# Second attention of a four-layer language-model tower as a static pipeline, in one phase with the expert layer's end

## The chip, the cores and the metric

One core of a Trainium2 chip runs the whole program. The metric is the device time of one execution in microseconds; times of before are the median of three executions. Names of engines are those of the profile: PE (matrix engine), DVE (vector), ACT (scalar), POOL (GpSimd), SP (here it only issues transfers).

## The reference

4096 tokens (64 sequences of 64) of width 256 pass an embedding and four layers, each added to its input. Cut to its core:

```python
h = L0_tok_W[x] + L0_tok_b
h = h + attn0(layernorm(h))      # 16 heads with relative positions
h = h + experts0(layernorm(h))   # 8 experts of 128, best 2 of each token, and 2 shared
h = h + attn1(layernorm(h))      # 2 heads of 128, causal, rotary on a half of each head
h = h + block1(h)                # 8 query heads, 2 key heads, then 8 experts of 896, best 2

def attn1(x):                    # per sequence of 64
    q, k, v = (x @ w for w in (wq, wk, wv))
    q, k = fractional_rope(q) / sqrt(128), fractional_rope(k) / sqrt(128)
    p = softmax(causal(q @ k.T))
    return concat_heads(p @ v) @ wo
```

All weights of block1 are quantised to 4 bits in groups of 128 on the fly (`qgroup`), and so are its keys and values: scale and base from the largest and smallest of a group, then `(clip(round(w / scale) + base, 0, 15) - base) * scale`.

## The kernel before

The tokens are 32 tiles of 128 rows; `core.h` keeps all of them in SBUF. The program runs in phases, each a function with one instruction stream per engine, and ends each with `core.end_phase()`, a barrier of all engines. The streams are in order; semaphores written by hand (`done`, `full`, `out`, `free`, `dma`) tie them. Eight PSUM banks are given to jobs round robin (`ring`); `full` is "written by PE", `out` "drained", `free` "may be written again".

**ffn0** does three things in a row. Eight chunks of four tiles: norm, router, shared experts, and scattering of the rows to their experts. Then 39 tiles of 256 routed rows through their expert. Then, for each of the 32 tiles, two indirect DMAs on POOL (L1515) gather its two expert rows into one of four slots `yg`, and DVE adds them to h (L1698). Between these, in all three, stand pieces of `ExpertWeights` (`ew`), which quantises the last layer's weights: 24 thirds of an expert (j), each third in steps of six pieces (`sub`): DVE takes extremes and scales, ACT scales and rounds 14 blocks of 128x128 (L981), POOL clips nine of them (L989) and DVE five, DVE scales them back (L1005), PE turns them in four jobs (L1016) over banks 6 and 7, ACT and DVE write the high and low half to `ew_turned`, SP stores each expert (L913). The last seven steps of six pieces stand in the gather part (`gathered_steps`).

**attn1** loads its weights (SP), clears the expert rows in memory by six transfers of 1664 KB (L1879), splits the weights into f16 high and low parts (ACT, then DVE), and runs a hardware loop over eight chunks of four tiles (`Fori`). In a chunk every engine does one piece for all four tiles before the next piece: DVE norms (L161 to L171), PE turns x, projects q, k (512 columns) and v (256) in six passes each (high and low parts, L219 to L221), ACT drains (L1921, L1925), POOL makes the rotation products (L1893, L1896, L1899), DVE adds them (L1957), PE turns q and k (L2012), ACT drains, PE makes scores (L2018), DVE scales, masks and takes the maximum (L1961, L1966), ACT the exponentials (L1933), DVE the reciprocal of the sum (L1969), POOL the probabilities (L1904), PE turns them (L2026) and multiplies by v (L2032), ACT and DVE split the result (L1938, L1977), PE projects it, DVE adds it to h (L1982). At the chunk's end all engines wait for each other (`ends`).

**block1** is a static pipeline already. Its `step(t)` does pieces of tiles t-2 to t+3. The part that matters here is the quantising of a tile's keys and values on DVE, after the drain on ACT (L2373):

```python
v.tensor_tensor(x, x, by, ALU.mult).then_inc(d_quant.sem, 1)                       # L2458
v.scalar_tensor_tensor(x, x, ROUND, lo, ALU.add, ALU.max).then_inc(d_quant.sem, 1) # L2461
v.scalar_tensor_tensor(x, x, ROUND, hi, ALU.subtract, ALU.min)                     # L2463
```

Before it DVE adds the rotated parts of the next tile (L2491), takes extremes, makes the scales (the inverse at L2441) and adds the epsilon to a sum of squares (L2508), for which POOL waits at L2333; POOL goes on with the rotation products (L2314, L2318) that L2491 adds. After it come the norm's rows (L2513), the split of x (L2517) and the maxima (L2468). ACT's copies of turned queries and keys are L2369.

Of the kernel before, what the change touches and what calls it, by code (L numbers as in the profile page):

```python
# [5 lines left out]
F32 = mybir.dt.float32  # L6
F16 = mybir.dt.float16
# [219 lines left out]
def attn0(core, a):  # L227
# [10 lines left out]
    with ExitStack() as ctx:  # L238
# [142 lines left out]
        with nc.Block() as block:  # L381
# [147 lines left out]
            def _(dve):  # L529
                nc.vector.memset(core.h[:, TILES:TILES + U, :], 0.0)  # L530
# [756 lines left out]
def ffn0(core, a):  # L1287
# [4 lines left out]
    E, R, HD, S = 10, 8, 128, 2  # L1292
    XC = 4
    LOADS, YO, GATHERS = 4, 4, 4
    with ExitStack() as ctx:
# [29 lines left out]
        rul = sb("f0_routed_ul", [P, 3, MT], F16)  # L1325
        top = TopTwo(core, "f0", sb)
# [18 lines left out]
        first_gathered = 2 * CHUNKS + 6  # L1345
        gathered = [(first_gathered + n // ew.SUBS, n % ew.SUBS) for n in range((ew.STEPS - first_gathered) * ew.SUBS)]

        def gathered_steps(t):
            return gathered[t * len(gathered) // TILES:(t + 1) * len(gathered) // TILES]
# [7 lines left out]
        for i in range(-2, MTILES + 1):  # L1357
            order += [(n, t) for n, t in (("rx", i + 2), ("rp", i + 1), ("ry", i - 1)) if 0 <= t < MTILES]
        bk = Banks(core, ring(order, range(6)) + ew.plan((6, 7)))
# [26 lines left out]
        s_hr = Stage(core, "f0_h_routed_added", 2)  # L1386

# [3 lines left out]
        def flat3(x):  # L1391
            return x.rearrange("p e n -> p (e n)")

# [21 lines left out]
        with nc.Block() as block:  # L1415
            @block.sync
            def _(sp):
# [31 lines left out]
                for i in range(-3, MTILES + 2):  # L1449
# [12 lines left out]
                    if 0 <= i < 36 and i % ew.SUBS == 0:  # L1462
                        weights(routed_step(i)[0])
                for t in range(MTILES - YO, MTILES):
                    dma(sp, d_yo, t, YO)
                for j in range(first_gathered, ew.STEPS + 2):
# [7 lines left out]
            def _(pool):  # L1474
# [3 lines left out]
                def rstd(c):  # L1478
                    ts = slice(c * U, (c + 1) * U)
# [31 lines left out]
                for t in range(TILES):  # L1511
                    if t >= GATHERS:
                        done(pool, s_hr, t - GATHERS, 1)
                    for i in range(2):
                        pool.indirect_dma_start(out=yg[:, t % GATHERS, i, :], out_offset=None, in_=a["rows_out"],  # L1515
                                                in_offset=bass.IndirectOffsetOnAxis(ap=pl.packed[:, t, i:i + 1], axis=0))\
# [1665 lines left out]
```

## Time and profile before

| | us |
|---|---|
| median of three (2576.81, 2587.61, 2587.56) | 2587.56 |
| the profiled execution, device time | 2582.96 |
| its span in the trace | 2581.2 |
| ffn0, gather part | 884 to 1018 |
| attn1 with its entry | 1018 to 1247 |
| last attention (block1's loop) | about 1320 to 1810 |

Busy over the span: PE 1739.1 us (67%), DVE 1538.9 (60%), POOL 1391.2 (54%), ACT 1209.2 (47%). No engine bounds the kernel as a whole, so the shares of the page say little of a change; the stages do. A row of the windows gives, for a stretch, each engine's busy us with its number of instructions, the clock granted to PE (1.00 is 2.4 GHz, 0.50 is 1.2 GHz) and what the DMA engines moved. A row of a group gives busy us and mean ns of one, then the idle time of the engine just before these instructions and what ended it. In a timeline, [0.37 <-POOL ...] means that the engine sat idle for 0.37 us until that instruction of POOL was done.

### The profile page before, as it was taken

The numbers are of one execution on the slowest core, as the hardware profiler recorded it, in microseconds if no ns is written. First come the engines' busy times: TensorE is split into PE (matmuls) and PEld (weight loads), VectorE is DVE, ScalarE is ACT, GpSimd is POOL, SyncE is SP. The second block draws the span as 40 slices with busy tenths as digits, with TensorE's granted clock in tenths as the row PEclk, the third lists the DMA queues.
The fourth block names the chain that finished last, engine by engine and source line by source line (L and its number), as shares of the span: only waits on it lengthen the run. The fifth ranks groups of instructions, "written<-read, shape, count | busy, mean of one in ns | idle before, by whom it ended". The sixth has DMA issues, their size and how long they took to land. (4 is left out here: it accounts for less than half of the span.)

```text
span 2581.2 us, 51630 instructions
## 1 busy us (share of the span) xinstructions
PE 1739.1 (67%) x16960; PEld 1328.4 (51%) x16961; DVE 1538.9 (60%) x3225; ACT 1209.2 (47%) x2930; POOL 1391.2 (54%) x1549
## 2 busy tenths in 40 slices
PE   3899981654557611788348888888306999999950
PEld 1566761333346511455225666666205888888840
DVE  3777762788956654566858888888402333333333
ACT  2667751466647631455335655565103444444420
POOL 5555562486735586343157877887272333333346
PEclk9999996767778755899679999999657999999985
DMA  4756533324356334300100000000226301111135
GB/s 117 210 159 165 165 85 109 113 71 147 130 190 203 125 97 150 153 0 0 41 7 1 1 1 1 1 1 1 88 104 248 119 33 41 41 41 36 38 124 152
DMA packets 145635, 226.24 MB, mean 88 GB/s; under 512 B 77760, under 2 KB 104640, under 8 KB 138176
## 3 DMA queue, kind: packets, MB, share of 16 engines
q1 hardware_dynamic: 120416, 165.87, 19.8%
q0 software_dynamic: 13824, 37.77, 4.6%
q10 hardware_dynamic: 11232, 20.45, 2.4%
q8 instruction: 99, 1.62, 0.3%
q14 instruction: 64, 0.52, 0.1%
HBM read 114.15 MB, written 109.90 MB: 87 GB/s over the span
## 5 line engine op out<-in xcount | busy, mean ns | idle before, releaser
L2821 POOL TENSOR_TENSOR ex_ul<-ex_u,ex_uh 128x256 f16<-128x256 f32 x273 | 182.8, 670 | 365.9 <-ACT ex_uh L2860 365.9
L2910 DVE SCALAR_TENSOR_TENSOR ex_u<-ex_silu,ex_scales,bank 128x256 f32<-128x256 f32 x273 | 131.1, 480 | 232.6 <-ACT ex_silu L2855 154.6
L989 POOL TENSOR_SCALAR ew_stage<-ew_stage,ew_lowest,ew_highest 128x128 f32<-128x128 f32 x216 | 188.5, 883 | 41.3 <-ACT ew_stage L981 31.3
L2860 ACT CAST ex_uh<-ex_u 128x256 f16<-128x256 f32 x273 | 110.5, 405 | 204.8 <-DVE ex_u L2910 193.4
L1016 PE MATMUL bank<-ident,ew_stage 128*128 128x128 f32 x336 | 73.6, 369 | 192.6 <-DVE ew_stage L1005 150.3
L219 PE MATMUL bank<-ex_weights,ex_uh 128*128 x546 | 149.0, 273 | 23.8 <-POOL ex_ul L2821 23.7
L1016 PEld LDWEIGHTS bank<-ident,ew_stage 128*128 128x128 f32 x336 | 53.3, 189 | 209.3 <-issue 155.5
L2855 ACT ACTIVATE ex_silu<-bank,ex_scales 128x256 f32<-128x256 f32 x273 | 129.0, 473 | 67.5 <-PE bank L221 65.3
L2974 PE MATMUL bank<-ex_xh,ex_weights 128*128 128x256 f16 x546 | 149.9, 274 | 7.9 <-SPq L2811 6.1
L2363 ACT ACTIVATE b_s<-bank,b_minus_max 128x128 f32<-128x128 f32 x256 | 92.0, 392 | 131.5 <-DVE b_minus_max L2468 131.5
L219 PE MATMUL bank<-ex_xh,ex_weights 128*128 128x256 f16 x546 | 149.6, 274 | 0.0
L2975 PE MATMUL bank<-ex_xl,ex_weights 128*128 128x256 f16 x546 | 149.6, 274 | 0.0
L220 PE MATMUL bank<-ex_xl,ex_weights 128*128 128x256 f16 x546 | 149.6, 274 | 0.0
L221 PE MATMUL bank<-ex_xh,ex_weights 128*128 128x256 f16 x546 | 149.5, 274 | 0.0
L220 PE MATMUL bank<-ex_weights,ex_uh 128*128 x546 | 149.0, 273 | 0.0
L221 PE MATMUL bank<-ex_weights,ex_ul 128*128 x546 | 148.8, 273 | 0.0
L2314 POOL TENSOR_TENSOR b_sin_part<-b_qkv,b_cos_sin 128x128 f32<-128x128 f32 (+1 forms) x128 | 130.1, 1036 | 25.2 <-ACT b_qkv L2373 22.7
L981 ACT ACTIVATE ew_stage<-ew_stage,ew_round,ew_inv_scale 128x128 f32<-128x128 f32 x336 | 137.3, 485 | 7.6 <-DVE ew_inv_scale L962 7.6
L436 POOL TENSOR_TENSOR a_s<-a_s,a_max 128x1024 f32<-128x1024 f32 x32 | 67.5, 2110 | 120.6 <-DVE a_max L569 120.6
L480 ACT COPY a_qr<-bank 128x512 f32<-128x512 f32 x128 | 74.3, 682 | 87.2 <-PE bank L668 87.2
L2318 POOL TENSOR_TENSOR b_qkv<-b_qkv,b_cos_sin 128x1024 f32<-128x1024 f32 x64 | 100.3, 1566 | 5.0
L2894 DVE TENSOR_TENSOR ex_xl<-bank,ex_xh 128x512 f16<-128x512 f32 x39 | 27.0, 692 | 126.8 <-ACT ex_xh L2846 126.8
(450 smaller groups left out, 6265.8 us busy)
## 6 DMA issues: line engine op xcount, KB each, us to landing
qr<-a_qr SPq DMA_DIRECT2D x32, 1024.0 KB, 4.5
ew_stage<-in_L_ffn_w SPq DMA_DIRECT2D x24, 896.0 KB, 6.8
wx<-ew_turned SPq DMA_DIRECT2D x8, 2240.0 KB, 10.3
ex_weights<-wx SPq DMA_DIRECT2D x8, 2240.0 KB, 9.2
a_srel<-qr SPq DMA_DIRECT2D x64, 256.0 KB, 4.7
f_xn<-routed_rows SPq DMA_DIRECT2D x39, 256.0 KB, 2.9
expert_rows_out<-f_silu_and_u SPq DMA_DIRECT2D x39, 256.0 KB, 2.1
expert_rows_in<-a_zero_rows SPq DMA_DIRECT2D x6, 1664.0 KB, 14.9
```

What stands on the lines that cost most here:

```text
L219: nc.tensor.matmul(out, a[0], b[0], start=start, stop=False)
L220: nc.tensor.matmul(out, a[0], b[1], start=False, stop=False)
L221: return nc.tensor.matmul(out, a[1], b[0], start=False, stop=stop)
L981: self.core.nc.scalar.activation(x, x, ACT.Identity, bias=self.magic[:, :], scale=self.col(self.inv, j)[:, g:g + 1])\
L989: self.core.nc.gpsimd.tensor_scalar(x, x, self.col(self.lo, j)[:, g:g + 1], self.col(self.hi, j)[:, g:g + 1], ALU.max, ALU.min).then_inc(s ...
L1016: last = self.core.nc.tensor.transpose(bk.tile(job)[:, n * P:(n + 1) * P], self.st[:, j % self.SLOTS, g, :], self.core.ident[:, :])
L2314: nc.gpsimd.tensor_tensor(sin[:, :, f, :], src[:, :, 1 - f, :], rot[:, 1, f * 64:(f + 1) * 64].unsqueeze(1).to_broadcast([P, n, 64]), ALU. ...
L2821: nc.gpsimd.tensor_tensor(ul[:, j % SL, :], uu[:, j % SL, :], uh[:, j % SL, :], ALU.subtract)\
L2855: nc.scalar.activation(sil[:, j % SL, :], bk.tile(("p", j))[:, 0:MT], ACT.Silu, scale=sc[:, j // FB, j % FB:j % FB + 1])\
L2910: nc.vector.scalar_tensor_tensor(uu[:, j % SL, :], sil[:, j % SL, :], sc[:, j // FB, FB + j % FB:FB + j % FB + 1], bk.tile(("p", j))[:, MT ...
L2974: nc.tensor.matmul(sums, wq, xh[:, i, kd, :], start=True, stop=False)
L2975: nc.tensor.matmul(sums, wq, xl[:, i, kd, :], start=False, stop=False)
```

## The change

`attn1` as a phase of its own is gone; `ffn0` becomes `ffn0_attn1`. Its third part is now one unrolled loop of 49 steps on each engine, from i = -9 to 39, in which each piece of work belongs to another tile: the gather of tile i+9, the adds of tile i+6 with its norm statistics, and the attention of tiles i+1 to i-7, then one piece of `ew`. The buffers of the attention lie over those that the expert layer no longer needs (so the order's rows name them `f_w13h`, `f_w2h`, `f_w2l`, `f_xh`). Its weights are loaded by SP while the last routed tiles run. The six transfers that cleared the expert rows become 39 of 256 KB at the end of SP's stream. The copy of the turned probabilities moves from DVE (L1973) to ACT, and the normalising of x from DVE (L171) to ACT.

The loops, cut to their order (waits, operands and the `live(t)` tests left out):

```python
# gpsimd
for i in range(a_first, a_last):
    t = i - 4        # waits for the reciprocal: sc = sc * rc
    ...              # every fourth step: rstd of a chunk
    t = i + 9        # two indirect DMAs, after the adds of t - 4
    t = i - 1        # waits for the q and k drain: three rotation products
    ew.gpsimd(pool, *later_step(i))
# vector
    t = i - 2        # waits for POOL's three products: rotation add
    t = i            # low part of x, after ACT's high part
    t = i - 3        # scores: scale and mask, maximum
    t = i - 4        # reciprocal
    t = i + 6        # gathered rows: two adds into h; norm statistics
    t = i - 6        # low part of the head outputs, after ACT's high part
    t = i - 7        # add into h
    ew.vector(dve, *later_step(i), bk)
# scalar
    t = i            # high part of x
    t = i - 2        # drain of turned q and k
    t = i - 5        # drain of turned probabilities
    t = i - 1        # drains of q and k, of v
    t = i - 3        # two exponentials, after the maximum
    t = i - 6        # high part of the head outputs
    t = i + 1        # normalised x
    ew.scalar(act, *later_step(i), bk)
# tensor
    # turn x(i); turn q, k(i-2); scores(i-3); turn probabilities(i-5);
    # project q, k and v(i-1); times v(i-6); project out(i-7)
    ew.tensor(pe, *later_step(i), bk)
```

SP's end, and the diff of the second edit:

```diff
 for j in range(first_later, ew.STEPS + 2):
     weights(j)
 sp.wait_ge(ew.s_small.sem, ew.s_small.value(E1 - 1, 11))
 sp.dma_start(a["scales"], ew.kept[:, :, :].rearrange("p e f -> p (e f)")).then_inc(ew.s_kept, 16)
+for t in range(MTILES):
+    sp.dma_start(a["rows_in"][t * MT:(t + 1) * MT, :].rearrange("(p b) d -> p (b d)", b=2), zero[:, :])\
+        .then_inc(cleared, 16)
+sp.wait_ge(cleared, 16 * MTILES)
 sp.wait_ge(ew.s_out, E1 * 16)
```

```diff
 # block1, scalar
 if f.real():
     scaled(f, "q1", flat2(qkv[:, f.k % U, 4:8, :]), rq[:, :])
+    after(act, d_small, f, 2)
+    for i in range(2 * KVH):
+        last = nc.scalar.activation(kv[:, f.k % 2, i, :], kv[:, f.k % 2, i, :], ACT.Copy,
+                                    scale=inv[:, f.k % 2, i:i + 1])
+    last.then_inc(d_quant_by.sem, 1)
 # block1, vector, digits
-    v.tensor_tensor(x, x, by, ALU.mult).then_inc(d_quant.sem, 1)
     after(dve, d_small, t, 6)
-    after(dve, d_quant, t, 0)
+    after(dve, d_quant_by, t)
     v.scalar_tensor_tensor(x, x, ROUND, lo, ALU.add, ALU.max).then_inc(d_quant.sem, 1)
```

A memset of four spare tiles of h at the program's start goes too.

POOL's stream before, at the end of the gather part and the start of the attention's loop (`f_silu_and_u` holds the gathered rows):

```order
L1515 DMA f_silu_and_u<-expert_rows_out,f_packed_slots 128x256 x2
L989 TENSOR_SCALAR ew_stage<-ew_stage,ew_lowest,ew_highest 128x128 x4
L1515 DMA f_silu_and_u<-expert_rows_out,f_packed_slots 128x256 x18
...
L1892 ISA
L1893 TENSOR_TENSOR a_sin_part<-a_qk,a_cos_sin 128x4x32
L1896 TENSOR_TENSOR a_sin_part<-a_qk,a_cos_sin 128x4x32
L1899 TENSOR_TENSOR a_cos_part<-a_qk,a_cos_sin 128x256
L1903 REGISTER_ALU
L1904 TENSOR_TENSOR a_s<-a_s,a_rsum 128x256
```

and now, one step of the loop with a chunk's rstd (L1589 is the probabilities' product):

```order
L1589 TENSOR_TENSOR f_w2h<-f_w2h,a_rsum 128x256
L1554 TENSOR_TENSOR f_var_eps<-f_mean_var,eps 128x4
L1556 TENSOR_TENSOR f_rstd<-f_var_eps,minus_half 128x4
L1598 DMA f_silu_and_u<-expert_rows_out,f_packed_slots 128x256 x2
L1605 TENSOR_TENSOR f_w13h<-f_w13h,a_cos_sin 128x4x32
L1607 TENSOR_TENSOR f_w13h<-f_w13h,a_cos_sin 128x4x32
L1609 TENSOR_TENSOR f_w13h<-f_w13h,a_cos_sin 128x256
L988 TENSOR_SCALAR ew_stage<-ew_stage,ew_lowest,ew_highest 128x128 x2
```

The gathers now stand between the product that frees the next tile's probabilities and the rotation products. DVE's stream in one step of the loop, now (L1852 to L1871 answer to L1969, L1698, L1977 and L1982 of before, which stood apart or in other phases):

```order
L1835 TENSOR_TENSOR f_w13h<-f_w13h 128x4x64
L1839 TENSOR_TENSOR f_w13h<-bank,f_w13h 128x256
L1844 SCALAR_TENSOR_TENSOR f_w2h<-bank,a_mask 128x256
L1848 TENSOR_REDUCE a_minus_max<-f_w2h 128x2
L1852 RECIPROCAL a_rsum<-a_sum 128x2
L1859 SCALAR_TENSOR_TENSOR h<-f_silu_and_u,f_shares,h 128x256 x2
L1740 BN_STATS f_stats<-h 128x6
L1742 BN_AGGR f_mean_var<-f_stats 128x2
L1866 TENSOR_TENSOR f_w2l<-bank,f_w2l 128x256
L1871 SCALAR_TENSOR_TENSOR h<-bank,h 128x256
L995 TENSOR_SCALAR ew_stage<-ew_stage,ew_lowest,ew_highest 128x128 x5
L1004 SCALAR_TENSOR_TENSOR ew_stage<-ew_stage,ew_scaled_by 128x896
```

One tile's piece each, where before four tiles' pieces of a kind followed each other. ACT in one step of the last attention, before:

```order
L2373 ACTIVATE b_qkv<-bank,b_rms_for_queries 128x512
L2391 ACTIVATE b_squares,b_sum_squares<-b_x_and_attention 128x256
L2373 ACTIVATE b_qkv<-bank,b_rms_for_queries 128x512
L2369 COPY b_qt<-bank 128x256
L2369 COPY b_qt<-bank 128x512 x2
```

and now:

```order
L2353 ACTIVATE b_qkv<-bank,b_rms_for_queries 128x512
L2371 ACTIVATE b_squares,b_sum_squares<-b_x_and_attention 128x256
L2353 ACTIVATE b_qkv<-bank,b_rms_for_queries 128x512
L2377 ACTIVATE b_kv<-b_kv,b1kv_inv_scale 128x128 x4
L2349 COPY b_qt<-bank 128x256
L2349 COPY b_qt<-bank 128x512 x2
```

The four scalings stand ahead of the copies that PE's scores wait for.

## Rows read from the trace of the kernel before

**Rows 1.** Stages: length, busy us (count) of PE, PEld, DVE, ACT, POOL; clock; DMA.

```profile
680.00:884.00 204.00, 135.48 (x1022) 110.54 (x1019) 134.57 (x259) 126.99 (x310) 101.38 (x121) 0.82 0.54 182
884.00:1018.00 134.00, 25.15 (x98) 18.55 (x98) 76.05 (x144) 38.80 (x94) 108.98 (x109) 0.51 0.30 97
1018.00:1045.00 27.00, 2.61 (x10) 1.61 (x11) 7.52 (x19) 4.48 (x5) 4.12 (x3) 0.50 0.86 344
1045.00:1247.00 202.00, 163.22 (x1088) 118.75 (x1086) 124.29 (x334) 103.73 (x279) 82.33 (x144) 0.94 0.05 22
```

**Rows 2.** Groups of the gather stage: busy us, mean ns, idle before.

```profile
L1515 POOL DMA_INDIRECT f_silu_and_u<-expert_rows_out,f_packed_slots x64 | 69.3, 1082 | 20.9 <-issue 12.2 <-DMA expert_rows_out<-f_silu_and_u 4.5 <-DVE h L1698 2.2
L989 POOL TENSOR_SCALAR ew_stage<-ew_stage,ew_lowest,ew_highest 128x128 f32<-128x128 f32 x45 | 39.7, 893 | 0.6
L1698 DVE SCALAR_TENSOR_TENSOR h<-f_silu_and_u,f_shares,h 128x256 f32<-128x256 f32 x64 | 33.0, 515 | 60.3 <-DMA f_silu_and_u<-expert_rows_out,f_packed_slots 59.1
```

**Rows 3.** POOL's timeline in one attention chunk: start us, us, what.

```profile
1123.02 1.01 POOL L179 TENSOR_TENSOR a_rstd<-a_var_eps,minus_half 128x4 f32<-128x4 f32 x1
...
1130.12 0.72 POOL L1899 TENSOR_TENSOR a_cos_part<-a_qk,a_cos_sin 128x256 f32<-128x256 f32 x1
1135.96 2.32 POOL L1904 TENSOR_TENSOR a_s<-a_s,a_rsum 128x256 f32<-128x256 f32 x4 [5.11 <-DVE a_rsum L1969]
```

**Rows 4.** DVE's timeline in the same chunk.

```profile
1132.57 0.42 DVE L1961 SCALAR_TENSOR_TENSOR a_s<-bank,a_mask 128x256 f32<-128x256 f32 x1 [1.27 <-PE bank L2018]
...
1135.72 0.41 DVE L1969 RECIPROCAL a_rsum<-a_sum 128x2 f32<-128x2 f32 x3
```

**Rows 5.** Groups of the second attention's loop, shapes kept apart.

```profile
L1933 ACT ACTIVATE a_s<-a_s,a_minus_max 128x128 f32<-128x128 f32 x64 | 25.1, 394 | 6.2 <-DVE a_minus_max L1966 6.2
...
L1921 ACT ACTIVATE a_qk<-bank 128x512 f32<-128x512 f32 x32 | 19.1, 597 | 28.6 <-PE bank L221 28.6
L1957 DVE TENSOR_TENSOR a_qk<-a_cos_part,a_sin_part 128x256 f32<-128x256 f32 x32 | 18.7, 583 | 25.9 <-POOL a_cos_part L1899 25.9
...
L1925 ACT ACTIVATE a_v<-bank 128x256 f32<-128x256 f32 x32 | 12.3, 384 | 2.5 <-PE bank L221 0.7
...
L1938 ACT CAST a_oh<-bank 128x256 f16<-128x256 f32 x32 | 11.9, 372 | 23.8 <-PE bank L2032 22.8
```

**Rows 6.** PE's timeline in the same chunk.

```profile
1124.60 0.38 PE L219 MATMUL bank<-a_wh,a_xh 128*128 128x512 f16 x1
...
1125.68 0.38 PE L221 MATMUL bank<-a_wh,a_xl 128*128 128x512 f16 x1
...
1128.50 1.04 PE L2012 MATMUL bank<-ident,a_qk 128*128 128x128 f32 x8
```

**Rows 7.** The window in which the expert rows are cleared.

```profile
1028.00:1054.50 26.50, 12.11 (x50) 6.43 (x51) 10.78 (x30) 7.42 (x11) 7.21 (x14) 0.57 0.99 404
```

**Rows 8.** Timelines of DVE, POOL, ACT and PE in one step of the last attention.

```profile
1534.37 0.14 DVE L2508 TENSOR_SCALAR b_sum_squares_eps<-b_sum_squares 128x1 f32<-128x1 f32 x1
...
1544.23 1.58 DVE L2491 TENSOR_TENSOR b_qkv<-b_qkv,b_sin_part 128x1280 f32<-128x1280 f32 x1 [0.37 <-POOL b_qkv L2318]
...
1549.56 0.15 DVE L2508 TENSOR_SCALAR b_sum_squares_eps<-b_sum_squares 128x1 f32<-128x1 f32 x1
1549.62 0.68 DVE L2458 TENSOR_TENSOR b_kv<-b_kv,b1kv_inv_scale 128x512 f32<-128x512 f32 x1
...
1549.78 0.93 POOL L2333 TENSOR_TENSOR b_rms<-b_sum_squares_eps,minus_half 128x1 f32<-128x1 f32 x1 [1.19 <-DVE b_sum_squares_eps L2508]
...
1548.42 1.33 ACT L2369 COPY b_qt<-bank 128x256 f32<-128x256 f32 x3
...
1539.04 0.44 PE L2616 MATMUL bank<-ident,b_hn_rows 128*128 128x128 f32 x2 [0.42 <-DVE b_hn_rows L2513]
...
1543.63 0.27 PE L219 MATMUL bank<-b_woh,b_oh 128*128 128x256 f16 x1 [1.26 <-DVE b_ol L2481]
```

**Rows 9.** Scaling activations of 128x128 on ACT, nine in a row.

```profile
906.05 3.56 ACT L981 ACTIVATE ew_stage<-ew_stage,ew_round,ew_inv_scale 128x128 f32<-128x128 f32 x9
```

More of the change, by code:

```diff
@@ L1343, in routed_step, with later_step @@
             return 2 * CHUNKS + i // ew.SUBS, i % ew.SUBS
[L1345 to L1349, printed above, removed]
+        first_later = 2 * CHUNKS + 6
+        def later_step(i):
+            n = i + GATHER_AHEAD
+            return first_later + n // ew.SUBS, n % ew.SUBS
@@ new lines, in ffn0_attn1, with cut @@
+        old13h, old13l = (x[:, :, :, :, :].rearrange("p w e k n -> p (w e k n)").bitcast(F32) for x in (w13h, w13l))
+        old2h, old2l = (x[:, :, :].rearrange("p e n -> p (e n)").bitcast(F32) for x in (w2h, w2l))
+        def cut(x, at, n, bufs):
+            return x[:, at:at + n * bufs].rearrange("p (b n) -> p b n", b=bufs)
+        qk = cut(old13h, 0, 2 * NH * DH, 2).rearrange("p b (h n) -> p b h n", h=2 * NH)
+        tc = cut(old13h, 1024, 4 * NH * ROT, 2).rearrange("p b (h n) -> p b h n", h=2 * NH)
@@ L1463, in _ @@
                         weights(routed_step(i)[0])
+                    if i == 36:
+                        full(sp, "m", 16, 3)
+                        for w, n in enumerate(("wq", "wk", "wv")):
+                            for h in range(NH):
+                                sp.dma_start(a_st[:, :, w, h, :], a["L1_attn_" + n][h].rearrange("(k p) n -> p k n", p=P))\
+                                    .then_inc(a_loaded, 16)
+                        sp.dma_start(a_sto, a["L1_attn_wo"].rearrange("(k p) n -> p k n", p=P)).then_inc(a_loaded, 16)
+                        sp.dma_start(rot[:, :, :], a["rot_a1"]).then_inc(a_loaded, 16)
+                        sp.dma_start(mask[:, :], a["causal_mask"]).then_inc(a_loaded, 16)
                 for t in range(MTILES - YO, MTILES):
                     dma(sp, d_yo, t, YO)
-                for j in range(first_gathered, ew.STEPS + 2):
+                for j in range(first_later, ew.STEPS + 2):
                     weights(j)
@@ L1510, in _ @@
                 pool.wait_ge(pl.s_table, pl.PACKED_AT)
[L1511 to L1516, printed above, removed]
-                            .then_inc(d_yg.sems[t % GATHERS], 16)
-                    for j, n in gathered_steps(t):
-                        ew.gpsimd(pool, j, n)
+                pool.wait_ge(a_loaded, 9 * 16)
@@ L1692, in _ @@
                         ew.vector(dve, *routed_step(i), bk)
[L1693 to L1701 removed]
+                dve.wait_ge(a_whd, 2)
@@ L3087, in program @@
         with ExitStack() as rows:
[L3088 removed]
+            core.h = rows.enter_context(nc.sbuf_tensor("h", [P, TILES, D], F32))
             attn0(core, a)
             if upto > 1:
[L3091 to L3093 removed]
+                ffn0_attn1(core, a)
             if upto > 3:
```

485 lines of the change are left out of this document (221 added, 264 removed).

## The prediction

> **What bounds the kernel now.** I read the windows by stage first [rows 1]. They cut the stretch that the change touches into three: the gathers with the end of the expert weights' quantisation (884 to 1018 us), an exit, an entry and a set-up in which almost nothing runs (1018 to 1045), and the second attention's loop (1045 to 1247). The reader is to see that three different things limit them. In the first POOL is busy 109 of 134 us and PE 25. In the second PE works 2.6 of 27 us. In the third PE is busy 163 of 202 us at a granted clock of 0.94, DVE 124, ACT 104 and POOL 82: no engine is full, the four take turns inside a chunk of four tiles and meet at its end. A tile costs 134/32 = 4.2 us in the first stage and 202/32 = 6.3 us in the third, so 10.5 us for both, and with the gap the stretch is 363 us.
>
> Then I read the groups of instructions of the gather stage [rows 2] and the timelines of one chunk and its groups [rows 3 to 6]; from them come the durations below. Last I read the timeline of one step of the last attention [rows 8], where the second edit is.
>
> **One phase instead of two: what a step costs.** The new loop has 49 steps, i from -9 to 39. In each, every engine does one piece of each of up to eight tiles, and the gathers of tile i+9, the adds of tile i+6 and one sixth of a weight step. All engines run in order, so a step is as long as the longest way round from one step to the next, not as long as the busiest engine. I find two such ways.
>
> Way A, while gathers run (steps 4 to 22). POOL ends tile i-2's rotation parts; DVE adds them in the next step, 0.58 by L1957 [rows 5]; PE turns four blocks and runs four score passes, eight like those of L2012, 1.05 [rows 6]; DVE scales, masks and takes the maximum, (1135.72 - 1132.57)/4 = 0.79, then the reciprocal, 0.15 [rows 4]; POOL, which waits for that reciprocal, does the probabilities, 2.32/4 = 0.58 [rows 3], two gathers of 1.08 with 0.33 idle before each, 2.82 [rows 2], and the three rotation products, (1130.84 - 1124.03)/4 = 1.70, with a quarter of the rstd, 0.25 [rows 3]. With five handoffs of 0.07 (L2508's end to L2333 [rows 8]) that is 8.3 us. The weight clips, 1.5 of 0.89 a step [rows 2], hide in POOL's wait for the reciprocal, which is 2.6 us long. POOL's own work is 0.58 + 0.25 + 2.16 + 1.70 + 1.34 = 6.0 us, so it is not full even then.
>
> I add 0.3 us for DVE and POOL disturbing each other: the probabilities' product starts when DVE starts the two adds of the gathered rows, and an add like L1957 takes 0.58 in the mean here. The Trainium skill (SBUF - State Buffer, "Who interferes with whom") says that a VectorE instruction with two SBUF inputs contends with a GpSimd instruction that reads SBUF; by that rule one add, 0.5 us by L1698 [rows 2], could stand before the product in every step, and 19 steps would be 4 us longer than I take. No row here shows these two side by side.
>
> And 0.2 us for the clock: PE waits over 2 us in each step. The nearest stage is the routed one, where PE is busy 135 of 204 us, two thirds as it would be here, at 0.82 [rows 1]; a fully low clock would add 1.05 to way A. Taken: 8.8 us, from 8.0 to 9.8.
>
> Way B, without gathers (steps 23 to 32), closes through ACT and the end of DVE's queue: rotation add 0.58, PE's eight passes 1.05 and then the turned probabilities and the query-key product, 0.2 + 5 x 0.216 + 0.38 = 1.7 [rows 6], ACT's drains and exps 0.60 + 0.38 + 2 x 0.39 + 0.37 = 2.1 [rows 5], DVE's two last pieces, 0.8 like the two of [rows 4], its weight work, (76.05 - 33.0)/42 = 1.0 a step [rows 1, 2], and handoffs 0.3. Sum 7.6 us, from 7.0 to 8.6. (That this way also exists in A, where it gives 7.6, is why A rules there.)
>
> **The whole stretch.** Fill, nine steps of gathers and clips: 9 x (2.82 + 1.34) = 37, and 2 for the weights' conversion, which ACT and DVE do first: the first tile enters at 923. Step 0 costs 4.2, steps 1 to 3 lack the reciprocal, 2.82 + 1.34 + 1.70 + 0.25 = 6.1 each: 946. Then 19 x 8.8 = 167, to 1113, and 10 x 7.6 = 76, to 1189. The six steps that drain the pipe have ever fewer pieces, 4, 4, 2, 2, 1.5, 1.5: attention ends at 1204.
>
> It is not what ends the phase. On SP the clearing of the expert rows stands at the queue's very end, behind the store of the last expert's weights, whose last piece is made in step 32, at 1189. 39 x 256 KB = 10.2 MB at the 404 GB/s of the clearing before [rows 7] are 25 us, and 2 to land: 1217. Before, this ran under the attention's first chunks and cost nothing; now its cover is the 15 us of draining, and about 12 are bare. For leaving the phase I take 3 us, an estimate: the gap of 27 us [rows 1] holds an exit, an entry, loads and a set-up. The next phase starts at 1220 instead of 1247: **27 us less**. So what is saved is the gap. The overlap itself saves next to nothing: from the conversion's end at 886 to 1220 are 334 us, against 134 + 202 = 336 of the two stages apart. A step with both jobs, 8.8, is only 1.7 under their 10.5, and filling, draining and clearing take that back.
>
> **The scale product on ACT.** DVE loses L2458, 0.68 a tile (22 us in 32 tiles), and ACT gets four activations. DVE looks like the bound there, but the timeline says otherwise [rows 8]: L2491 waits 0.37 for POOL, and POOL starts its long chain at L2333 after 1.19 idle, on DVE's L2508. The circle is L2508 at 1534.37, POOL's chain to L2491 at 1544.23, DVE's work back to L2508 at 1549.56: 15.2 us a tile, and the product stands behind L2508, outside it. Nor does DVE reach the rounding sooner: the four activations take 3 x 0.39 + 0.48 = 1.6 us by L981 [rows 9] and can start only when the inverse is there, made by DVE just ahead of four small operations and L2508, about 1548.9; they end at 1550.5, where the product ended at 1550.3. On ACT they push the copies that start at 1548.42 [rows 8] back by 2 us, and with them PE's scores and the rest of its queue; its scores would start 1.6 us later, and PE has 1.26 us before L219 and 0.42 before L2616 to take that. I take **0**, from -10 (0.3 a tile, if POOL is disturbed less) to +16 (0.5 a tile, if PE's slack is short). The memset at the start is under the first loads: 0.
>
> **The sum.** The profiled execution took 2583.0 us with a span of 2581.2; less 27 is **2556 us**, against a median of 2587.6, which lies 4.6 above that execution. About 0.5% (13 us) is what a measurement of this kernel can tell from no change.
>
> **The rivals.** *The steps flow better* (0.20): no disturbance and full clock give 8.0 and 7.0 us, 15 and 6 us less, so 2535. For it: rows 4 and 6 show short handoffs; against it: POOL's gathers vary.
>
> *The clock falls* (0.11), the case on the slower side. In each step PE has one wait of over 2 us, in the old loop one of such length in a chunk of four tiles. At 1.2 GHz PE alone needs twice 163.22 x 0.94/32 = 9.6 us, with turned weights and its first wait 10.9. 19 x 2.1 + 10 x 3.3 = 73 us more: 2629. It decides from 0.93 us a step on (27/29), which is somewhat over a third of that. Against it: the routed stage, equally broken up, has 0.82. The Trainium skill (TensorE: Matmul & The Clock Gate, "A second HAM failure mode: psum-queue depth-cycling") tells of a kernel in which cycling through PSUM banks leaves small idles between groups of matmuls, so that the clock goes up and down; this loop, eight jobs over six banks, has that shape, and by the rule the time would lie between 2556 and 2629.
>
> *ACT's new work slows the last attention* (0.13): 0.5 us a tile, 2572. For it: the late copies above. Against it: PE's two waits.
>
> *The phase is merged but nothing comes of it* (0.12): way A costs 9.8 and B 8.6, because lumps of DVE's weight work (five clips and half a third's scaling in one step, some 2.5 us) fall in ways that are not hidden. 19 + 10 us more give 2585.
>
> The forecast itself has 0.44. The range takes in the better flow, the slower last attention and the lumps: **2526 to 2592**. Chances: faster by over 0.5% (under 2575) 0.72, within 0.5% 0.17, slower 0.11.
>
> **What would show it.** In the trace after: the first query-key product of the second attention near 927 and the last add into h near 1204; a period near 8.8 us between POOL's probability products while gathers run, and POOL idle ahead of them on DVE's reciprocal; near 7.6 later, ended by DVE's queue; the clock between 0.8 and 0.9 in that stretch; SP's 39 clearing transfers starting near 1190 and ending last; the next phase near 1220; and 15.2 us a step in the last attention, with DVE's first rounding waiting for ACT. Wrong would be: the clearing hidden, POOL full, a period set by PE's passes, or a step of the last attention that differs from 15.2 by over 0.2.

## The result and the profile after

The changed kernel took 2552.82 us in the median of four executions (2543.40 to 2553.82), the kernel before 2584.11 beside it; the ratio is 0.9877, with an interval of 0.9852 to 0.9901. Measured again with the last experiments (e9) it took 2548.94 and had 0.9860 (0.9839 to 0.9880). So it is 31 to 36 us faster, where 27 were predicted. The profiled execution took 2553.08 us; its span is 2551.3 against 2581.2.

The windows of the new phase, cut where its steps change (the columns are those of [rows 1]):

```profile
892.00:955.00 63.00, 23.18 (x97) 14.47 (x98) 46.75 (x98) 25.80 (x62) 50.54 (x57) 0.61 0.28 91
955.00:1119.00 164.00, 110.95 (x665) 78.03 (x664) 97.13 (x240) 90.92 (x258) 115.39 (x151) 0.88 0.14 45
1119.00:1187.00 68.00, 54.34 (x374) 39.53 (x372) 33.73 (x91) 40.58 (x116) 23.57 (x43) 0.95 0.03 14
1187.00:1197.00 10.00, 7.29 (x57) 5.42 (x55) 5.17 (x15) 4.16 (x16) 1.61 (x3) 1.00 1.01 389
1197.00:1219.00 22.00, 0.00 (x0) 0.00 (x0) 0.00 (x0) 0.00 (x0) 0.00 (x0) 0.58 0.96 356
```

From top to bottom: the fill, the 19 steps with gathers, the ten without, the pipe's drain, and 22 us in which no engine does anything while the DMA engines are 96% busy. The two stages and the gap of [rows 1], 884 to 1247, have become 892 to 1219. Counted from the first gather to the next phase's first statistics the stretch took 362.0 us before (885.2 to 1247.2) and 326.5 now (892.9 to 1219.4): 35.5 less, and 32.0 less in e9. I use this measure below, since the parts ahead of it vary from execution to execution: the first scatter of rows starts anywhere from 477.0 to 487.0 us in the executions profiled, and in this one at 487.0.

The groups that answer to [rows 2] and [rows 5]:

```profile
L1598 POOL DMA_INDIRECT f_silu_and_u<-expert_rows_out,f_packed_slots x64 | 66.0, 1031 | 20.5 <-issue 13.8 <-DMA expert_rows_out<-f_silu_and_u 5.5 <-ACT ew_stage L980 0.8
L988 POOL TENSOR_SCALAR ew_stage<-ew_stage,ew_lowest,ew_highest 128x128 f32<-128x128 f32 x45 | 40.8, 908 | 0.3
L1859 DVE SCALAR_TENSOR_TENSOR h<-f_silu_and_u,f_shares,h 128x256 f32<-128x256 f32 x64 | 36.3, 568 | 5.1 <-DMA f_silu_and_u<-expert_rows_out,f_packed_slots 4.0
L1589 POOL TENSOR_TENSOR f_w2h<-f_w2h,a_rsum 128x256 f32<-128x256 f32 x32 | 23.1, 722 | 84.3 <-DVE a_rsum L1852 84.3
```

The work costs what it did (gathers 1031 ns for 1082, clips 908 for 893). What is new is in the last row: POOL waited 84.3 us for DVE's reciprocal, ahead of the 32 products. A short step and a long one show why. POOL, from product to product:

```profile
988.39 0.77 POOL L1589 TENSOR_TENSOR f_w2h<-f_w2h,a_rsum 128x256 f32<-128x256 f32 x1 [0.87 <-DVE a_rsum L1852]
989.32 1.07 POOL L1598 DMA_INDIRECT f_silu_and_u<-expert_rows_out,f_packed_slots  x1 [0.16 <-issue]
990.69 0.94 POOL L1598 DMA_INDIRECT f_silu_and_u<-expert_rows_out,f_packed_slots  x1 [0.30 <-issue]
...
992.48 0.72 POOL L1609 TENSOR_TENSOR f_w13h<-f_w13h,a_cos_sin 128x256 f32<-128x256 f32 x1
993.18 1.83 POOL L988 TENSOR_SCALAR ew_stage<-ew_stage,ew_lowest,ew_highest 128x128 f32<-128x128 f32 x2
995.88 0.77 POOL L1589 TENSOR_TENSOR f_w2h<-f_w2h,a_rsum 128x256 f32<-128x256 f32 x1 [0.87 <-DVE a_rsum L1852]
...
999.97 0.77 POOL L1609 TENSOR_TENSOR f_w13h<-f_w13h,a_cos_sin 128x256 f32<-128x256 f32 x1
1006.02 0.78 POOL L1589 TENSOR_TENSOR f_w2h<-f_w2h,a_rsum 128x256 f32<-128x256 f32 x1 [5.28 <-DVE a_rsum L1852]
```

PE and DVE between them:

```profile
993.71 0.66 PE L1981 MATMUL bank<-ident,f_w13h 128*128 128x128 f32 x4 [1.78 <-DVE f_w13h L1835]
994.20 0.61 PE L1988 MATMUL bank<-f_w13l 128*128 128x128 f32 x4
...
1002.99 1.11 PE L1981 MATMUL bank<-ident,f_w13h 128*128 128x128 f32 x4 [3.57 <-DVE f_w13h L1835]
```

```profile
988.22 1.22 DVE L1859 SCALAR_TENSOR_TENSOR h<-f_silu_and_u,f_shares,h 128x256 f32<-128x256 f32 x2
...
993.23 0.43 DVE L1835 TENSOR_TENSOR f_w13h<-f_w13h 128x256 f32<-128x256 f32 x1 [0.45 <-POOL f_w13h L1609]
...
994.85 0.42 DVE L1844 SCALAR_TENSOR_TENSOR f_w2h<-bank,a_mask 128x256 f32<-128x256 f32 x1 [0.86 <-PE bank L1988]
...
999.13 2.47 DVE L995 TENSOR_SCALAR ew_stage<-ew_stage,ew_lowest,ew_highest 128x128 f32<-128x128 f32 x5
1001.51 1.08 DVE L1004 SCALAR_TENSOR_TENSOR ew_stage<-ew_stage,ew_scaled_by 128x896 f32<-128x896 f32 x1
1002.51 0.42 DVE L1835 TENSOR_TENSOR f_w13h<-f_w13h 128x256 f32<-128x256 f32 x1
1004.99 0.42 DVE L1844 SCALAR_TENSOR_TENSOR f_w2h<-bank,a_mask 128x256 f32<-128x256 f32 x1 [1.72 <-PE bank L1988]
```

The short step (988.39 to 995.88) is the predicted way A: POOL 4.84 us from the product to the end of the rotation, DVE's add 0.48, PE's eight passes 1.14, mask, maximum and reciprocal 1.03, together 7.49 (each piece is taken up to the start of the next, so the handoffs are inside). The next one takes 10.14: POOL has finished at 1000.74, but DVE, in order, is still at five clips and a scaling, so its add comes 1.75 us late, and then PE, after 3.57 us of waiting, makes the turn in 1.11 instead of 0.66 and the scores the same way, 0.9 us more. Of the 18 periods between the first 19 products, ten are short or nearly so (7.49 to 8.03) and eight long (8.88 to 10.15); the mean is 153.94/18 = 8.55.

The end of SP's stream and DVE at the border of the phases:

```profile
1184.24 0.32 SPq L912 DMA_DIRECT2D wx<-ew_turned  x1
1184.60 0.43 SPq L1537 DMA_DIRECT2D expert_scales<-ew_scales_kept  x1
1185.08 30.50 SPq L1539 DMA_DIRECT2D expert_rows_in<-f_zero_rows  x39
```

```profile
1195.91 0.43 DVE L1871 SCALAR_TENSOR_TENSOR h<-bank,h 128x256 f32<-128x256 f32 x1 [0.59 <-PE bank L221]
1219.40 2.71 DVE L2074 BATCH_NORM_STATS2 bw_stats<-h 128x6 f32<-128x256 f32 x8 [23.06 <-PEq L123]
```

The attention is done at 1196.3; 23.1 us follow in which the program waits for the 39 clearing transfers and then leaves the phase. The last of their packets ends at 1217.6.

In the last attention, where the second edit is:

```profile
1551.87 0.15 DVE L2491 TENSOR_SCALAR b_sum_squares_eps<-b_sum_squares 128x1 f32<-128x1 f32 x1
1552.56 0.69 DVE L2444 SCALAR_TENSOR_TENSOR b_kv<-b_kv,b1kv_lowest_highest 128x512 f32<-128x512 f32 x1 [0.55 <-ACT b_kv L2377]
```

```profile
1552.10 0.55 POOL L2313 TENSOR_TENSOR b_rms<-b_sum_squares_eps,minus_half 128x1 f32<-128x1 f32 x1 [1.19 <-DVE b_sum_squares_eps L2491]
1552.61 3.45 POOL L2294 TENSOR_TENSOR b_sin_part<-b_qkv,b_cos_sin 128x512 f32<-128x512 f32 x2
```

DVE's rounding waits for ACT, as predicted; POOL's wait of 1.19 us stands as before ([rows 8]), but its operation behind it takes 0.55 us for 0.93.

### The profile page after: what moved, and what is told of

Its sections match the earlier page's. It is cut to its first block and busy times, and to the rows that moved or that the text cites. A ratio compares the mean times of both kernels' runs of the same rounds, so it can differ in the third digit from the quotient of the medians.

```text
span 2551.3 us, 51047 instructions
## 1 busy us (share of the span) xinstructions
PE 1751.8 (69%) x16952; PEld 1336.8 (52%) x16953; DVE 1496.4 (59%) x3138; ACT 1261.0 (49%) x3129; POOL 1377.9 (54%) x1546
## 3 DMA queue, kind: packets, MB, share of 16 engines
q8 instruction: 107, 1.75, 0.3%
## 5 line engine op out<-in xcount | busy, mean ns | idle before, releaser
L1015 PE MATMUL bank<-ident,ew_stage 128*128 128x128 f32 x336 | 66.8, 338 | 114.3 <-DVE ew_stage L1004 84.6
L436 POOL TENSOR_TENSOR a_s<-a_s,a_max 128x1024 f32<-128x1024 f32 x32 | 67.5, 2111 | 124.0 <-DVE a_max L568 124.0
```

The lines of the kernel that those rows point to most:

```text
L1015: last = self.core.nc.tensor.transpose(bk.tile(job)[:, n * P:(n + 1) * P], self.st[:, j % self.SLOTS, g, :], self.core.ident[:, :])
```

## The experiments

Each is timed against the kernel before, which took 2583 to 2585 us beside all of them. The stretch is the one from the first gather to the next phase; steps are the 18 periods with gathers.

| | median us | ratio, 95% interval | stretch | mean step |
|---|---|---|---|---|
| changed | 2552.82 | 0.9877 (0.9852 to 0.9901) | 326.5 | 8.55 |
| e9 changed, again | 2548.94 | 0.9860 (0.9839 to 0.9880) | 330.0 | 8.63 |
| e1 clearing ahead of the stores | 2534.80 | 0.9815 (0.9801 to 0.9829) | 314.7 | 8.58 |
| e2 product back on DVE | 2550.44 | 0.9875 (0.9860 to 0.9890) | 329.3 | 8.67 |
| e3 gathers last | 2520.20 | 0.9752 (0.9738 to 0.9765) | 301.7 | 7.44 |
| e4 PE kept busy | 2545.77 | 0.9857 (0.9842 to 0.9872) | 325.6 | 8.57 |
| e5 deviation later | 2542.68 | 0.9841 (0.9825 to 0.9857) | 320.3 | 8.28 |
| e6 clips split | 2546.38 | 0.9859 (0.9843 to 0.9875) | 329.7 | 8.63 |
| e7 before, second edit alone | 2580.37 | 0.9985 (0.9971 to 0.9999) | 362.1 | |
| e8 four moves | 2500.84 | 0.9680 (0.9665 to 0.9695) | 286.9 | 7.35 |
| e10 clearing in the middle | 2526.54 | 0.9796 (0.9771 to 0.9821) | 307.9 | 8.57 |
| e11 three moves | 2499.46 | 0.9679 (0.9663 to 0.9696) | 280.1 | 7.16 |

### The bare clearing: e1, e10

```diff
+for t in range(MTILES):
+    sp.dma_start(a["rows_in"][t * MT:(t + 1) * MT, :]...)
 for j in range(first_later, ew.STEPS + 2):
     weights(j)
 ...
-for t in range(MTILES):
-    sp.dma_start(a["rows_in"][t * MT:(t + 1) * MT, :]...)
```

> The changed kernel with one move on SP's queue: the 39 clearing transfers of rows_in are issued before SP's last weights loop instead of behind the last stores. In the changed kernel they are issued from 1185.1 to 1215.6 (30.5 us), the last add of h ends at 1196.3 and the next phase's first statistics stand at 1219.4. Theory (the clearing lies bare at the phase's end): the phase ends about 3 us behind the last add, so the whole is 19 to 23 us shorter than the changed kernel, about 2532 us, ratio to the kernel before 0.980. Rival (the transfers only move: 10 MB in the middle of the gathers and of the weights' stores delay these, and the steps of the static pipeline grow by as much): within 5 us of the changed kernel, about 2550 us.

By the medians it is 14 to 18 us less, under the 19 to 23 that I expected. The next phase started 4.3 us behind the last add (1204.0 after 1199.7) instead of 23.1, so 18.8 us of bareness went; but the stretch is only 12 to 15 us shorter. The rest was given back in the fill: from first gather to first product 69.1 us for 62.5. The waits of ACT from 915 to 960 us name it:

```profile
ACT ew_turned L1029 <- DMA wx<-ew_turned: 8.9, 1, 8.9
```

In the changed kernel this wait is not in that stretch. SP's queue shows why: the 39 transfers occupy it for 30.7 us, and the store of an expert's weights, which left at 908.1 in the changed kernel, stood behind them. It is not the issuing itself that takes so long. The first four, up to 890.27, were issued in 1.80 us (first row); after that the DMA engines are fully busy (share 1.02, 370 GB/s from 890 to 919.2), and the queue advances at their pace.

```profile
888.46 1.80 SPq L1535 DMA_DIRECT2D expert_rows_in<-f_zero_rows  x4
```

```profile
888.46 30.71 SPq L1535 DMA_DIRECT2D expert_rows_in<-f_zero_rows  x39
919.22 1.07 SPq L912 DMA_DIRECT2D wx<-ew_turned  x1
```

The rival is half right: the gathers do land later beside the clearing (median 4.6 us from 890 to 920, for 2.8 in the changed kernel), but they are issued three steps ahead of their adds, and the steps keep 8.58. e10 puts the transfers behind the seventh expert's store, inside the loop over j:

```diff
 weights(j)
+if (j - ew.TURN_LAG) // 3 == E1 - 1 and (j - ew.TURN_LAG) % 3 == 0:
+    for t in range(MTILES):
+        sp.dma_start(a["rows_in"]...)
```

> The changed kernel with the 39 clearing transfers issued right behind SP's store of the seventh expert's weights, at about 1045 us, in the middle of the steps. Issued ahead of all stores they gave 18 us, but held the next store of weights back by 11 us (908 to 919), and the stretch from the first gather to the first probabilities' product grew from 62.5 to 69.1 us. Theory (that was a price of the place in SP's queue, not of the transfers' bandwidth): both are avoided, the fill is 62 to 64 us again, the bare 23 us at the end become 4 to 5, and the whole is 2528 to 2532 us. Rival (the 10 MB at 400 GB/s delay the gathers wherever they stand, and the steps under them grow by 1 to 2 us each): about 2535 us as before, with steps at 1045 to 1080 us of over 9 us.

```profile
899.50 134.60 SPq L912 DMA_DIRECT2D wx<-ew_turned  x2
1034.14 34.40 SPq L1538 DMA_DIRECT2D expert_rows_in<-f_zero_rows  x39
```

The fill was 62.4 us, the next phase 4.3 us behind the last add, the steps 8.57: 22.4 us less than e9 by the medians, 22.1 in the stretch. The gathers beside the 10 MB again landed later (4.1 us for 2.8), and again it cost the steps nothing. So the whole bare clearing was to be had, and e1's loss was its place ahead of a store that ACT soon waited for. Whether that store would have been late on a queue of its own too, since the DMA engines were full, is not shown.

### What closes a step: e3, e5

```diff
 t = i - 4        # product of the probabilities
-t = i + 9        # two gathers
 t = i - 1        # three rotation products
+t = i + 9        # two gathers
 ew.gpsimd(pool, *later_step(i))
```

> The changed kernel with POOL's order in a step turned: the two gathers (2.4 us in a step) stand behind the three rotation products instead of ahead of them. Theory (a step with gathers is a circle over POOL: DVE's reciprocal, the probabilities' product, the gathers, the rotation products, DVE's add, PE's turn, and the gathers lie on it): the short steps fall from 7.5 us to about 6.4 (POOL's own work in a step: 0.8 + 1.6 + 1.8 + 2.2), 19 steps lose about 1.1 us each, 20 us in all, about 2533 us, and PE's wait ahead of the turn of q and k shrinks by 1 to 2 us. Rival (a step is closed by PE, ACT or DVE anyway, POOL's order only moves its idle time): less than 5 us, about 2550 us.

Way A exists. The 18 periods fell by 20.0 us against the changed kernel and 21.4 against e9 (8.63 to 7.44), the shortest to 6.2 to 6.3, and the stretch by 28.3 against e9. From 946 to 1085 us PE's wait for DVE's rotation add fell from 29.4 us (16 waits) to 22.0 (18 waits), 0.6 us a step where I had expected 1 to 2, and POOL's for the reciprocal more:

```profile
POOL f_w2h L1589 <- DVE a_rsum L1852: 34.3, 16, 5.3
```

```profile
POOL f_w2h L1589 <- DVE a_rsum L1852: 12.6, 8, 3.1
```

(the changed kernel, then e3: us, times, longest). In e3 18 steps lie in that window, in the changed kernel 16. The saving per step, 1.1 to 1.2, is the 2.4 us of the gathers cut short by the next bound; in the shortest steps that is POOL's own work of 6.2 us. The median fell by 29 to 33, more than the 20 I expected: in the trace the steps without gathers gave another 2.6 to 4.0 us and the fill 2.2 to 2.9.

e5 leaves the gathers and moves the reciprocal deviation, once in four steps, behind the rotation products:

```diff
 # gpsimd
-if i % U == 2 and live(i + 2):
-    rstd(CHUNKS + (i + 2) // U)
 t = i + 9        # two gathers
 t = i - 1        # three rotation products
+if i % U == 2 and live(i + 2):
+    rstd(CHUNKS + (i + 2) // U)
```

> The changed kernel with the attention's reciprocal deviation (two operations of GpSimd, 1.4 us, once in four steps) moved from behind the probabilities' product to behind the rotation products, and DVE's offset that waits for it to behind the gathers' adds. The gathers keep their place. Theory (whatever stands on POOL between the probabilities' product and the rotation products is on the circle of a step): the four or five steps that now take 9.9 us lose the 1.4 us and, as PE's wait shrinks below 2 us, the 0.9 us of low clock too: 1.4 to 2.3 each, 6 to 11 us in all, about 2544 us. Rival (these steps are long for another reason, DVE's and ACT's work of the weights' preparation that falls together with them): less than 3 us, about 2551 us.

Steps 6 and 18 fell from 9.9 to 7.74, by 2.2, as the theory has it. Others grew (step 8 from 7.49 to 8.62, with a granted clock of 0.87 where it was 1.00; the cause stays open), and the 18 periods lost 5 to 6 us together. By the medians it is 6 to 10 us, so the theory stands at the lower end of what it gave.

### What makes a step long: e4, e6

e4 makes PE's turn of x, two transposes, six times over in six of the steps with a long wait of PE, so 10 transposes more in each (12 in the rows below, and not the 20 more of the recorded expectation):

```diff
-for kd in range(KD):
+for kd in list(range(KD)) * (6 if i in (7, 10, 11, 16, 19, 22) else 1):
     mm = nc.tensor.transpose(bank("ax", t)..., axn[:, t % XN, kd * P:(kd + 1) * P], core.ident[:, :])
```

> The changed kernel with the two x turns of six long steps (those in which PE stands idle 2.7 to 3.6 us ahead of the turn of q and k) issued six times over, 20 transposes more in each, inside PE's idle time; the result is not changed. Theory (the long steps hold 1 us each of PE at the lower of its two clocks: turn and score passes take 1.11 + 1.06 us there, 0.66 + 0.61 elsewhere): PE enters the turn at the higher clock, the long steps shrink by 0.9 to 1.0 us, 5 to 6 us in all, about 2547 us, and the turn reads 0.66. Rival (the lengthened turn of x itself delays ACT and DVE and the clock falls nevertheless): no gain or up to 6 us longer, the turn still 1.1 us for four.

```profile
969.66 1.53 PE L1973 MATMUL bank<-ident,f_xn 128*128 128x128 f32 x12 [1.22 <-ACT f_xn L1727]
973.41 0.65 PE L1981 MATMUL bank<-ident,f_w13h 128*128 128x128 f32 x4 [2.22 <-DVE f_w13h L1835]
...
1002.95 1.53 PE L1973 MATMUL bank<-ident,f_xn 128*128 128x128 f32 x12 [0.89 <-ACT f_xn L1727]
1007.08 1.11 PE L1981 MATMUL bank<-ident,f_w13h 128*128 128x128 f32 x4 [2.60 <-DVE f_w13h L1835]
```

At four of the six places the turn reads 0.65 or 0.66, and there the first two steps are shorter by the 0.65 to 0.89 us that the clock holds (9.02 for 9.66 to 9.90, 9.28 for 10.14). At two places it reads 1.11 and 0.79. But the 18 periods sum to 154.3 us, between the changed kernel's 153.9 and e9's 155.3: other steps took it back, among them three whose turn now reads 0.98 to 1.12 where it had 0.66. So the low clock costs up to 0.9 us in a long step; that a kernel gains by keeping PE busy there is not shown.

e6 splits DVE's five clips, three in the first sub-step and two in the second:

```diff
-if sub == 0 and self.real(j - self.CLIP_LAG):
-    self.clipped_v(dve, j - self.CLIP_LAG)
+if sub < 2 and self.real(j - self.CLIP_LAG):
+    self.clipped_v(dve, j - self.CLIP_LAG, sub)
```

> The changed kernel with DVE's five clips of a weights step (2.5 us in one piece, and 1.1 us of scaling behind them, ahead of the add that releases PE) spread: three in the first sub-step, two in the second. Theory (DVE's lump makes every sixth step long, 10.1 us, by its own length beyond the 7.5 us circle): three steps of the 32 lose 1.0 us each and with luck the 0.9 us of low clock, 3 to 6 us in all, about 2548 us; the same code runs under the first attention, where it may give a few us more. Rival (the long step belongs to the clock or to POOL, the lump fits in DVE's idle time): under 2 us.

My theory falls as a gain. Step 9 went from 10.14 to 9.63, step 10 from 9.93 to 10.84; the pair costs 20.47 us where it cost 20.07. The step after the lump is long too, so what leaves the one lands on the path of the other: DVE's weight work stands ahead of its rotation add in both. Step 10 is one with the reciprocal deviation. Where the next step has none, the pair did get shorter: steps 15 and 16 took 18.13 us, for 19.03 in the changed kernel and 18.73 in e9. But the 18 periods sum to 155.4, e9's 155.3, and the ratio, 0.9859, is e9's. So the price of the lump, 1.75 us in steps 9, 15 and 21, is read from the trace; no run shows what its removal would give.

### The second edit: e2, e7

```diff
-after(act, d_small, f, 2)
-for i in range(2 * KVH):
-    last = nc.scalar.activation(kv[:, f.k % 2, i, :], ..., ACT.Copy, scale=inv[:, f.k % 2, i:i + 1])
+v.tensor_tensor(x, x, by, ALU.mult).then_inc(d_quant_by.sem, 1)
```

> The changed kernel with its second edit undone: in the last attention the keys' and values' product with the inverse scale is again one operation of DVE, and ScalarE's four are gone. Theory of the prediction (the product lies outside the circle of 15.2 us between DVE and POOL): within 3 us of the changed kernel, 2550 to 2556 us; the two traces put it at 2.7 us more, since the period there is 15.05 us in the changed kernel and 15.19 in the one before. Rival (the product relieved DVE on the path, 0.8 us in each of about 30 steps): 20 us or more above the changed kernel, about 2575 us.

e7 is the kernel before with that edit of the change alone, as the diff ahead of the prediction shows it.

> The kernel before with only the second edit: in the last attention the product with the inverse scale goes from DVE to four operations of ScalarE. Theory (it lies outside the circle): within 3 us of the kernel before, ratio 0.999 to 1.001. Rival (what the changed kernel gained in the last attention, 2.7 us between the first and last statistics there, came from this edit): 2.5 to 4 us faster, ratio 0.9985 to 0.999. A second rival (ScalarE's 1.3 us lands on the path in some steps): 5 us slower or more.

The medians hardly resolve it: e2 is 2.4 us under the changed kernel and 1.5 over e9, e7 3.5 under the kernel before, with an interval that just leaves out 1. The traces do. From the first to the last of POOL's 32 operations on 128x1 (L2333 before, L2313 now) it takes 463.5 us before and 463.6 in e2, both with the product on DVE, and 460.8 in the changed kernel and 459.5 in e7, both with it on ACT (458.5 to 460.8 in all eleven that have it there): 3 to 4 us. That is the first rival of e7, not its theory. Its place is in POOL's groups of that loop, before and in e7:

```profile
L2314 POOL TENSOR_TENSOR b_sin_part<-b_qkv,b_cos_sin 128x512 f32<-128x512 f32 (+1 forms) x116 | 118.2, 1039 | 2.3
...
L2333 POOL TENSOR_TENSOR b_rms<-b_sum_squares_eps,minus_half 128x1 f32<-128x1 f32 x32 | 28.5, 892 | 34.5 <-DVE b_sum_squares_eps L2508 34.5
```

```profile
L2315 POOL TENSOR_TENSOR b_sin_part<-b_qkv,b_cos_sin 128x512 f32<-128x512 f32 (+1 forms) x116 | 124.2, 1091 | 2.3
...
L2334 POOL TENSOR_TENSOR b_rms<-b_sum_squares_eps,minus_half 128x1 f32<-128x1 f32 x32 | 17.6, 551 | 34.5 <-DVE b_sum_squares_eps L2512 34.5
```

With DVE's product beside it, POOL's tiny operation on 128x1 takes 892 ns; without it, 551. That is 10.9 us less on the circle; 6.0 come back in the rotation products behind it, which now start together with DVE's first rounding. The Trainium skill (SBUF - State Buffer, "Who interferes with whom") says that a VectorE instruction with two SBUF inputs contends with a GpSimd instruction that reads SBUF; DVE's product is of that kind, and the trace agrees.

### All together: e8, e9, e11

e8 has the clearing of e1, the gathers and the deviation behind the rotation products, and e6's split. e9 is the changed kernel unaltered. e11 has the gathers, the deviation behind them, and e10's clearing.

> The changed kernel with four moves together: the clearing transfers early, the gathers behind the rotation products, the reciprocal deviation behind them too, DVE's clips split. Measured alone the first two gave 18 and 33 us. Theory (they lie at different places and add up): 2553 - 18 - 33 - 3 for the rest, about 2499 us, 2493 to 2505. Rival (POOL's own work of a step, 6.5 us and 1.4 more in every fourth, is the bound once the gathers are off the circle, so that the later deviation and the split clips bring nothing, and the 10 MB of clearing now meets shorter steps): 2503 to 2510 us.

> The changed kernel itself, unaltered, beside the next two. It gave 2552.8 us with one execution at 2543.4, and the kernel with its second edit undone gave 2550.4. Theory: the executions of these kernels spread by 10 us in the parts ahead of the edit, its median lies at 2548 to 2554 us, ratio 0.986 to 0.988, and the first gather starts at 885 to 890 us where the profiled execution of the changed kernel had 892.9. Rival: that 892.9 belongs to the change, and comes again.

> The changed kernel with three moves: the gathers behind the rotation products, the reciprocal deviation behind the gathers, and the clearing behind the seventh expert's store; DVE's clips are left as they were. All four moves with the clearing ahead of all stores gave 2500.8 us. Theory (the split of the clips brought nothing, and the clearing's new place gives 4 to 7 us): 2494 to 2498 us. Rival (with the gathers off the circle the stretch hangs on POOL's own work, and the clearing under it costs what it saved): 2500 to 2506 us.

e8 gave 2500.8, e11 2499.5: 3.2% less than the kernel before, and 49 us less than e9. For e8 that is as expected, for e11 a little worse than my 2494 to 2498. Adding up e10's 22, e3's 29 and e5's 6 gives 57, so 8 are missing. In the stretches it is 60.1 us for 49.9, and of these 10 only 2.3 lie in the 18 periods, where e3 and e5 could meet at the same bound; 4.0 lie in the steps behind them and 3.9 in the fill, parts in which the changed kernel and e9 themselves differ by 1.4 and 0.7. So most of what is missing has no cause shown. In e11 POOL goes without a pause from one product to the next in the short steps:

```profile
979.97 0.60 POOL L1590 TENSOR_TENSOR f_w2h<-f_w2h,a_rsum 128x256 f32<-128x256 f32 x1
...
984.61 1.57 POOL L988 TENSOR_SCALAR ew_stage<-ew_stage,ew_lowest,ew_highest 128x128 f32<-128x128 f32 x2
986.15 0.72 POOL L1590 TENSOR_TENSOR f_w2h<-f_w2h,a_rsum 128x256 f32<-128x256 f32 x1
```

6.18 us and no idle time ahead. Of the first 19 products 15 start so, and four wait for DVE's reciprocal, 0.9 to 1.4 us each: as a rule the circle through it is gone and POOL's own stream sets the step, though the mean is 7.16. Against e8 the stretch is 6.7 us shorter, of which 4.6 are the fill, but the median only 1.4; e8's profiled execution was its slowest, so how much the clearing's better place gives here stays unsure. e9's first gather stood at 891.2, not at the 885 to 890 that I expected, while nine variants of the changed kernel and e7 had 884.4 to 889.4; whether that is chance stays open. Nearly all of it arises ahead of the first scatter of rows (487.0 in the changed kernel, 484.7 in e9): from there to the first gather it is 405.9 and 406.5 us, and 403.6 to 409.3 in the others. The stretch leaves it out.

## Why the prediction was right, and where it was not

**The time.** 2556 was predicted, 2552.8 and 2548.9 measured; direction and order of events (the phases' border gone, a bare clearing at the end) are those predicted. The split of the saving is not. The forecast gave the whole of it to the border and next to nothing, 2 us, to the overlap with its fill, drain and clearing (334 us for the two stages' 336); by the same count these took 326.5 us, and 330.0 in e9, so 6 to 10 us less. Up to the last add alone the two jobs took 303.4 us (306.8 in e9) for 336, and then 23.1 us lay bare where the old gap had been 27. The next phase began at 1219.4 for 1220, but that closeness is luck, a sum of misses with both signs: the stretch started 7.7 us later than before, the fill took 62.5 us for about 61, and the rest, from the first product on, took 264.0 us where the forecast has 167 + 76 + 15 + 16 = 274.

**Way A** (predicted 8.3 for the circle, 0.3 and 0.2 on top, 8.8 in all; measured 8.55 to 8.63). The circle is right, as e3 shows, but its size was too large: 7.49. The gathers took 2.47 for 2.82, the rotation products 1.55 for 1.70, DVE's add 0.48 for 0.58, and the deviation's 0.25 is not in a short step at all; the probabilities' product was the one clearly longer, 0.77 for 0.58. The supplements were too small: the mean lies 1.1 us over the circle, where the forecast added 0.5. The deviation, which [rows 3] show by one of its two operations, comes as 1.4 in one step in four (e5); DVE's clips and scaling delay its add by 1.75 in one step in six, by the trace; and in six of the eight long steps PE's turn reads 1.08 to 1.12 for 0.66, up to 0.9 us of low clock (e4). That 8.8 came so near 8.55 is luck: a circle 0.8 too long against supplements 0.6 too small. So two rivals were each right in a part: the steps do flow better than forecast (the circle is below their 8.0), and "nothing comes of it" had named the lumps of DVE's weight work, and had priced them too high. The 19 steps: 163.8 us for 167.

**The port.** 0.3 us was taken; the product takes 0.77 us beside DVE's two adds and 0.61 without, and the two adds 1.22 for 1.03 (twice L1698's mean in [rows 2]). The Trainium skill's rule on contention (SBUF - State Buffer, "Who interferes with whom") could have put a whole add before the product; the rows say no: in the short step the product starts 0.17 us after the first add.

**The clock.** Granted 0.88 in the steps with gathers and 0.95 after; the slower case (2629) needed a low clock throughout. The granted clock was 0.73 to 0.85 in seven of the eight long steps, but also 0.71 in the first step and 0.88 in two other short ones. A long wait of PE does not settle it: in e9 the turn behind a wait of 3.44 us still took 0.66.

**Way B** (7.6): ten steps took 67.5 us, 6.75 each. The way itself holds: in a step of 5.89 us DVE's add and PE's turn and scores are followed by PE's query-key product, ACT's drains and exponentials, and DVE's two last pieces, and the next rotation add starts right behind these. The step of the forecast that failed was 1.0 us of weight work in each, which lies in a few instead (7.0 to 8.6), and the terms beside it were too long as well.

**The clearing.** Predicted: it runs from 1189, 25 us at 404 GB/s and 2 to land, to 1217, and 3 more us leave the phase. Measured: its packets move from 1190.7, behind those of the last store, to 1217.6, and the next phase starts 1.8 us later. All this while the DMA engines are full:

```profile
1190.70:1217.60 26.90, 4.64 (x38) 3.42 (x36) 3.46 (x10) 1.82 (x5) 0.61 (x1) 0.69 1.03 380
```

So its end came as forecast, at 380 GB/s for 404 ([rows 7] are of six large transfers). SP's 30.50 us of issuing are no bound of their own: they are stretched by the full DMA engines, and four such transfers went out in 1.80 us in e1, while these had room (share 0.36 from 888 to 890). What failed is the share that lay bare, 23.1 us from the last add to the next phase for 16 (1204 to 1220), because the attention ended earlier than forecast. With the clearing out of the way the border costs 4.3 us from the last add (e1, e10).

**The attention's end** at 1196.3 for 1204: way B and the drain, 9.6 us for 15.

**The second edit** (0, from -10 to +16): 3 to 4 us less. The product is not on the chain of waits, as predicted, but it does lengthen the circle, by what it disturbs POOL: that had been the reason of the lower bound only. ACT's later copies cost nothing. The rival of 2572 is out.

## What to carry to other kernels

In a static pipeline, follow the circle that closes a step, and put on each engine first what lies on it and last what has slack: here two gathers that nobody needed for several steps cost 28 us by standing ahead of three products. Work at the end of a queue that ran hidden becomes bare when phases are merged; move it, but look at what the queue holds behind its new place, since what stands behind many transfers waits until the DMA engines have taken them. Price lumps by the step that they fall into, not by their mean.

## What the runs showed of the hardware that I had not expected

A POOL operation on 128x1 took 892 ns with DVE's product of 128x512 beside it and 551 ns without: contention can cost an operation on 128 numbers 0.34 us. 39 transfers of 256 KB held SP's queue for 30.50 us, 0.78 each, and for 34.40 in the steps of e10, with the DMA engines full at 371 to 380 GB/s; while the DMA engines had room four of them went out in 1.80 us. Gathers beside them landed in 4.1 to 4.6 us for 2.8, which steps with gathers issued well ahead did not feel. After a wait of 3.57 us PE's four turns took 1.11 us, after one of 1.78 us 0.66; but after one of 3.44 us in e9 they took 0.66 too, so the wait alone does not tell the clock.
